# Self-attention written as functions of one tile: values projected once, the value bias folded into the output bias, x transposed in place

### What does this kernel compute?

```python
x = _layernorm(x + _L0_attn_ref(x, ...), axis=-1)
x = _layernorm(x + _L0_xattn_ref(x, ctx_2048, ...), axis=-1)
x = _layernorm(x + _L0_ffn_ref(x, ...), axis=-1)
x = _layernorm(x + _L1_attn_ref(x, L1_attn_Wq, L1_attn_bq, ...), axis=-1)
x = _layernorm(x + _L1_xattn_ref(32, 64, 256, L1_xattn_w, L1_xattn_u, x, ctx_2048), axis=-1)
x = _layernorm(x + _L1_ffn_ref(x, ...), axis=-1)

def _L1_attn_ref(x, Wq, bq, Wk, bk, Wv, bv, Wo, bo):
    ...
    q = x @ Wq.T + bq
    k = x @ Wk.T + bk
    v = x @ Wv.T + bv
    q = rope(q)
    k = rope(k)
    ...
    scores = jnp.einsum('bgqtd,bgsd->bgqts', q, k) / math.sqrt(QDIM)
    attn = jax.nn.softmax(scores, axis=-1)
    out = jnp.einsum('bgqts,bgsd->bgqtd', attn, v)
    out = out.transpose(0, 3, 1, 2, 4).reshape(b, s, HID)
    return out @ Wo.T + bo
```

### What does the change do?

The block is rewritten as functions of one tile, which each engine calls in an order of its own, over 22 slots (the last lag is 6). The values are projected once per tile (half the matmuls) into one half of a bank, and ScalarE's four copies place them in both halves of the partitions; the doubled transposed `x` and its two copies are gone. TensorE transposes `x` from where it lies. The value bias, multiplied by the output weights, is added to the output bias once at the start, and GpSimd's addition of it in each tile is gone. Scores, values and exponentials are taken one slot later than before; the second half of the rope goes on VectorE one slot later as well. Several small tiles have a second buffer, and the transposed `x` has four. The lines taken out stand in the kernel above; what is new or changed at the core:

```diff
--- before.py
+++ after.py
@@ -1430,18 +1430,11 @@
 def self_operands(nc, ctx, aps):
...
-        ("sb_qk", [2 * D], f32), ("sb_v", [D], f32), ("sb_o", [D], f32), ("scos", [2 * D], f32), ("ssin", [2 * D], f32),
+        ("sb_qk", [2 * D], f32), ("sb_v", [KT], f32), ("sb_o", [D], f32), ("scos", [2 * D], f32), ("ssin", [2 * D], f32),
...
         w_qk, w_v, w_o, b_qk, b_v, b_o, cos, sin, head_rows = operands.dst
-        xs, xT = sb("xs", [P, 2, D]), sb("xT", [P, 2, KT, P])
-        xTd = sb("xTd", [P, 2, KT, 2, 2, S])
+        bv_rows, b_out = sb("bv_rows", [P, KT, P]), sb("b_out", [P, D])
+        xT = sb("xT", [P, 4, KT, P])
...
-        smax, diff = sb("smax", [P, SH]), sb("diff", [P, SH * S])
+        smax, diff = sb("smax", [P, 2, SH]), sb("diff", [P, 2, SH * S])
...
-        exT = sb("exT", [P, HH, P])
-        rden, on, ob = sb("rden", [P, SH]), sb("on", [P, 2, D]), sb("ob", [P, 2, D])
-        oT, xb = sb("oT", [P, KT, P]), sb("xb", [P, 2, D])
+        exT = sb("exT", [P, 2, HH, P])
+        rden, on = sb("rden", [P, 2, SH]), sb("on", [P, 2, D])
+        oT, xb = sb("oT", [P, 2, KT, P]), sb("xb", [P, 2, D])
...
-        LAST_LAG = 5
+        LAST_LAG = 6
+        inside = lambda n: 0 <= n < TILES
...
+
+                pe.wait_ge(s["folded"], 1)
+                for k in range(KT):
+                    ins = nc.tensor.matmul(o_p[:, 0:D], bv_rows[:, k, :], w_o[:, k, :], start=(k == 0), stop=(k == KT - 1))
+                ins.then_inc(s["folded"], 1)
+
+            def transpose_x(n):
...
+
+                if inside(n):
+                    pe.wait_ge(s["xT_ready"], n + 1)
+                    wait_past(pe, s["qkb_ready"], n)
+                    for k in range(KT):
+                        ins = nc.tensor.matmul(qk_p[:, :], xT[:, n % 4, k, :], w_qk[:, k, :], start=(k == 0), stop=(k == KT - 1))
+                    ins.then_inc(s["qk_full"], 1)
...
+
+                if inside(n):
+                    pe.wait_ge(s["xT_ready"], n + 1)
+                    bank_free("vB_ready", "sums_ready")
+                    issued["vB_ready"] += 1
+                    for k in range(KT):
+                        ins = nc.tensor.matmul(v_p[:, 0:D], xT[:, n % 4, k, :], w_v[:, k, :], start=(k == 0), stop=(k == KT - 1))
                     ins.then_inc(s["v_full"], 1)
...
+            def transpose_o(n):
+
+                if inside(n):
+                    pe.wait_ge(s["on_ready"], 2 * n + 2)
+                    bank_free("xT_ready", "oT_ready")
+                    issued["oT_ready"] += 1
+                    for k in range(KT):
+                        ins = nc.tensor.transpose(tr_p[:, k * P:(k + 1) * P], on[:, n % 2, k * P:(k + 1) * P], shared["ident"][:, :])
...
+            for t in range(TILES + LAST_LAG):
+                if t == 1:
+                    fold_bias()
+                scores(t - 3)
+                values(t - 3)
+                transpose_o(t - 5)
+                transpose_qk(t - 2)
+                project_out(t - 5)
+                transpose_x(t)
+                transpose_ex(t - 4)
+                project_qk(t)
+                attend(t - 4)
 
...
+            def keep_xT(n):
+
+                if inside(n):
+                    act.wait_ge(s["xt_full"], n + 1)
+                    wait_past(act, s["qk_full"], n - 3)
+                    wait_past(act, s["v_full"], n - 3)
+                    nc.scalar.copy(xT[:, n % 4, :, :].rearrange("p k n -> p (k n)"), tr_p[:, 0:D]).then_inc(s["xT_ready"], 1)
+
...
+            def keep_v(n):
+
+                if inside(n):
+                    act.wait_ge(s["v_full"], n + 1)
+                    wait_past(act, s["pv_full"], n - 1)
+                    if n == 0:
+                        act.wait_ge(consts, 2)
+                    for bb in range(2):
+                        src = v_p[S * bb:S * (bb + 1), 0:D].rearrange("p (j h n) -> p j h n", h=2, n=SD)
+                        for r in range(2):
+                            ins = nc.scalar.copy(vB[S * r:S * (r + 1), n % 2, bb, :, r, 0:SD], src[:, :, r, :])
+                    ins.then_inc(s["vB_ready"], 1)
+
...
+            for t in range(TILES + LAST_LAG):
+                keep_oT(t - 5)
+                keep_xT(t)
+                keep_exT(t - 4)
+                keep_qT(t - 2)
+                exp(t - 3)
+                keep_v(t - 2)
 
...
+            def turn_cos(n):
+
+                if inside(n):
+                    pool.wait_ge(s["qkb_ready"], n + 1)
+                    nc.gpsimd.tensor_tensor(m1[:, n % 2, :], qkb[:, n % 2, :], cos[:, :], ALU.mult).then_inc(s["m1_ready"], 1)
+
+            def rope(n):
+
+                if inside(n):
+                    pool.wait_ge(s["m1_ready"], n + 1)
+                    pool.wait_ge(s["m_ready"], n + 1)
+                    wait_past(pool, s["qkT_full"], n - 1)
+                    nc.gpsimd.tensor_tensor(qk[:, n % 2, :], m1[:, n % 2, :], m2[:, n % 2, :], ALU.add).then_inc(s["rope_done"], 1)
+
+            def residual(n):
+
+                if inside(n):
+                    if n == 0:
+                        pool.wait_ge(s["folded"], 3)
+                    wait_past(pool, s["sums_ready"], n - 1)
+                    nc.gpsimd.tensor_tensor(xb[:, n % 2, :], X[:, n, :], b_out[:, :], ALU.add).then_inc(s["xb_ready"], 1)
+
+            def norm_scale(n):
+
+                if inside(n):
+                    rstd_step(nc, pool, s["var_ready"], s["rstd_ready"], n, mv[:, n % 2, :, :], 1, shared["neg_half"])
+
+            for t in range(TILES + LAST_LAG):
                 late.on_pool(pool, t)
-
-            every_slot(slot, LAST_LAG)
+                norm_scale(t - 5)
+                turn_cos(t)
...
+            for k in range(KT):
+                ins = nc.vector.tensor_scalar(bv_rows[:, k, :], shared["ones"][:, :], b_v[:, k:k + 1], None, ALU.mult)
+            ins.then_inc(s["folded"], 1)
             dve.wait_ge(consts, 1)
-
...
+            def keep_bias():
+
+                dve.wait_ge(s["folded"], 2)
+                nc.vector.tensor_tensor(b_out[:, :], o_p[:, 0:D], b_o[:, :], ALU.add).then_inc(s["folded"], 1)
+
+            def add_bias(n):
+
+                if inside(n):
+                    dve.wait_ge(s["qk_full"], n + 1)
+                    wait_past(dve, s["rope_done"], n - 1)
+                    nc.vector.tensor_tensor(qkb[:, n % 2, :], qk_p[:, :], b_qk[:, :], ALU.add).then_inc(s["qkb_ready"], 1)
+
+            def turn_sin(n):
+
+                if inside(n):
+                    dve.wait_ge(s["qkb_ready"], n + 1)
+                    v = lambda m: m.rearrange("p (h two n) -> p h two n", two=2, n=SD // 2)
+                    for half in range(2):
+                        ins = nc.vector.tensor_tensor(v(m2[:, n % 2, :])[:, :, half], v(qkb[:, n % 2, :])[:, :, 1 - half],
+                                                      v(sin[:, :])[:, :, half], ALU.mult)
+                    ins.then_inc(s["m_ready"], 1)
+
+            def spread_keys(n):
...
+            def invert(n):
+
+                if inside(n):
+                    dve.wait_ge(s["pv_full"], n + 1)
+                    nc.vector.reciprocal(rden[:, n % 2, :], heads_out[:, :, SD:VW].rearrange("p h a -> p (h a)")).then_inc(s["on_ready"], 1)
+
+            def normalize(n):
+
+                if inside(n):
+                    dve.wait_ge(s["on_ready"], 2 * n + 1)
+                    wait_past(dve, s["ot_full"], n - 1)
+                    nc.vector.tensor_tensor(on[:, n % 2, :].rearrange("p (h n) -> p h n", n=SD), heads_out[:, :, 0:SD],
+                                            rden[:, n % 2, :].rearrange("p (h a) -> p h a", a=1).broadcast_to([P, SH, SD]), ALU.mult)\
+                        .then_inc(s["on_ready"], 1)
...
+            def eps(n):
+
+                if inside(n):
+                    dve.wait_ge(s["counted"], 2 * n + 2)
+                    norm_eps(nc, 1, mv[:, n % 2, :, :]).then_inc(s["var_ready"], 1)
+
...
+            for t in range(TILES + LAST_LAG):
+                if t == 2:
+                    keep_bias()
+                late.on_vector(dve, t)
+                normalize(t - 5)
+                row_max(t - 3)
+                eps(t - 6)
+                subtract_max(t - 3)
+                add_residual(t - 5)
+                count(t - 5)
+                apply(t - 6)
+                spread_keys(t - 2)
+                turn_sin(t - 1)
+                add_bias(t)
+                invert(t - 4)
+                merge(t - 5)
...
     return {"sw_qk": np.concatenate([w["q"], w["k"]], 2), "sw_v": w["v"], "sw_o": w["o"],
-            "sb_qk": rep(np.concatenate([a["L1_attn_bq"], a["L1_attn_bk"]])), "sb_v": rep(a["L1_attn_bv"]), "sb_o": rep(a["L1_attn_bo"])}
+            "sb_qk": rep(np.concatenate([a["L1_attn_bq"], a["L1_attn_bk"]])), "sb_v": a["L1_attn_bv"].reshape(KT, P).T, "sb_o": rep(a["L1_attn_bo"])}
 
 
 
@@ -2220,6 +2361,7 @@
         shared["identb"] = identb
         cross = cross_operands(nc, ctx, aps)
         ternary = TernaryWeights(nc, ctx, aps)
```

(125 more changed lines are left out.)

173 lines of the change are left out of this document (40 added, 133 removed).

### What does the profiler show before the change?

How to read it: one execution, slowest core, us unless ns; L and a number is a source line. 1 busy time by engine, 2 the same in 40 slices (tenths; PEclk the granted TensorE clock), 3 DMA queues, 4 the chain that set the end, 5 groups by cost and what they waited for, 6 DMA issues and landing times. The chain is left out here.

```text
span 1275.2 us, 21102 instructions
## 1 busy us (share of the span) xinstructions
PE 1098.3 (86%) x6866; PEld 650.5 (51%) x6866; DVE 864.0 (68%) x1768; ACT 685.3 (54%) x1327; POOL 496.6 (39%) x480
## 2 busy tenths in 40 slices
PE   7999999999969999999998588874888883199986
PEld 3574564664644554554543366652555552145564
DVE  3536536355328999999997477763677775989662
ACT  3424425434648887888786277772344444345442
POOL 2413404314225455454542266652455563212110
PEclk9999999999979999999999699996899996599999
DMA  9200000000000000000000300000000000000000
GB/s 364 88 1 0 0 0 0 0 0 1 1 17 10 11 4 8 5 7 8 4 5 2 140 1 1 1 2 1 1 1 1 2 1 25 16 9 25 25 17 17
DMA packets 10608, 26.21 MB, mean 21 GB/s; under 512 B 1840, under 2 KB 5040, under 8 KB 10032
## 3 DMA queue, kind: packets, MB, share of 16 engines
q1 hardware_dynamic: 10400, 25.12, 5.4%
q10 hardware_dynamic: 144, 0.26, 0.1%
HBM read 23.28 MB, written 2.10 MB: 20 GB/s over the span
## 5 line engine op out<-in xcount | busy, mean ns | idle before, releaser
L899 DVE TENSOR_REDUCE b_nmax<-b_sp 128x2 f32<-128x512 f32 x256 | 168.8, 682 | 23.6 <-PE b_sp L668 22.9
L808 ACT ACTIVATE b_pt<-b_tp 128x512 f32<-128x512 f32 x256 | 139.1, 595 | 30.8 <-PE b_tp L680 30.7
L418 ACT COPY a_rot<-a_proj 64x512 f32<-64x512 f32 x80 | 46.6, 582 | 149.5 <-PE a_proj L315 138.1
L509 DVE TENSOR_TENSOR a_t<-a_proj,a_cosT 128x512 f32<-128x512 f32 x80 | 55.0, 688 | 102.5 <-ACT a_rot L419 102.4
L480 POOL TENSOR_TENSOR a_qr<-a_t 128x512 f32<-128x512 f32 x64 | 81.2, 1270 | 104.7 <-DVE a_t L510 104.7
L315 PE MATMUL a_proj<-a_xT,a_wq 128*128 (+1 forms) x256 | 119.0, 603 | 3.1 <-DVE a_t L509 3.1
L357 PE MATMUL a_accp<-a_wo,a_og 128*128 128x256 f32 x512 | 116.5, 382 | 0.0
L357 PEld LDWEIGHTS a_accp<-a_wo,a_og 128*128 128x128 f32 x512 | 96.2, 190 | 23.6 <-issue 11.6
L865 POOL TENSOR_TENSOR b_lo_part<-b_hi,b_xlo_rows 128x512 f32<-128x512 bf16 x64 | 67.4, 1054 | 101.5 <-ACT b_hi L793 101.5
L1151 POOL TENSOR_TENSOR c_h<-c_h 128x512 f32<-128x512 f32 x64 | 79.7, 1266 | 43.9 <-DVE c_h L1151 42.6
L668 PE MATMUL b_sp<-b_qks 32*128 32x256 bf16 x512 | 83.5, 273 | 8.0 <-DVE b_nmax L899 6.7
(11 more groups left out here) (237 smaller groups left out, 2379.2 us busy)
## 6 DMA issues: line engine op xcount, KB each, us to landing
w_fw<-in_fw SPq DMA_DIRECT2D x1, 3072.0 KB, 18.2
a_wq<-in_wqT SPq DMA_DIRECT2D x4, 512.0 KB, 8.4
a_wo<-in_woT SPq DMA_DIRECT2D x1, 2048.0 KB, 13.4
X<-in_x SPq DMA_DIRECT2D x1, 2048.0 KB, 19.1
b_cs<-in_ctx SPq DMA_DIRECT2D x16, 128.0 KB, 2.1
e_v<-in_ctxT SPq DMA_DIRECT2D x6, 256.0 KB, 2.8
out<-X SPq DMA_DIRECT2D x3, 512.0 KB, 3.0
f_zq_in<-in_zq_in SPq DMA_DIRECT2D x1, 1408.0 KB, 7.3
```

Source lines behind the costliest of these rows:

```text
L808: nc.scalar.activation(pt[:, j % 2, hh, :, :].rearrange("p k n -> p (k n)"), tp[hh % 2][:, :], ACT.Exp, scale=float(DC) ** -0.5).then_inc( ...
L899: nc.vector.tensor_reduce(nmax[:, j % 2, n, :], sp_[n % 2][:, :].rearrange("p (q n) -> p q n", q=QT), AX.X, ALU.max, negate=True).then_inc ...
```

### What were the times without the change?

| | before |
|---|---|
| time, median of 3 executions | 1281.29 us (1280.98 to 1281.37) |
| the profiled execution, its own time | 1276.69 us |
| its span | 1275.2 us |
| PE / DVE / ACT / POOL busy, share of the span | 86% / 68% / 54% / 39% |
| VectorE's first work in the self-attention block, to its first in the next block | 874.95 to 1069.12 us |
| the 16 additions of the q and k bias (one in each tile), first and last start | 881.20 and 1035.01 us |

### What did the forecast say?

It took a loop through TensorE, VectorE and GpSimd to bound the self-attention block. Full slots 14 to 15 us, first slots 14 and start 2, less 3 to 4 at the end, made about 26 us less: 1255 us, between 1242 and 1268.

### Did it help?

New time over old: 0.9773, so faster.

| | before | after |
|---|---|---|
| time, median of 4 executions | 1281.33 us (1280.98 to 1282.55) | 1252.76 us (1248.92 to 1257.6) |
| ratio to before | | 0.9773, 95% interval 0.9748 to 0.9798 |
| the profiled execution, its span | 1275.2 us | 1255.9 us |
| last norm of the block before, to the first bias addition | 9.33 us | 7.48 us |
| bias additions of tiles 0 to 5 (five slots that fill the pipeline) | 49.45 us | 28.33 us |

The kernel is 28.6 us faster by the medians. The self-attention block alone is 25.8 us shorter: 1.9 at its start, 21.1 in the filling slots, 17.6 in the full ones, and 14.7 given back in the drain. The profiled execution of the changed kernel was the slowest of its four, at 1257.6 us; its last norm of the block before comes at 877.02 us, 5.2 us later than in the profile of before. So the block is compared by its own marks here, not by the spans.

What follows compares the result with a forecast made beforehand.

Steps and rivals of the forecast that it cites:

- What binds the block: Self-attention block: a loop through TensorE, VectorE and GpSimd, not one engine, sets the slot of 10.25 us.
- VectorE's 7.9 us a slot, unchanged: Full slots of self-attention: VectorE's busy time was 7.9 us a slot and would still be 7.9 us.
- The full slot, 8.8 us: Full pipeline of self-attention: a slot falls by 1.45 us to 8.8 us, 14 to 15 us over some ten slots.
- TensorE's own busy time: Full slots of self-attention: TensorE's busy time falls from 8.9 to about 8.0 us a slot.
- The filling slots, 14 us less: First four or five slots: no longer waiting for rope's loop, they shrink from 10 to about 6 or 7 us.
- The end gives back 3 to 4 us: End of the self-attention block: the extra lag slot and the folding cost 3 to 4 us.
- The start, 2 us sooner: Start of the self-attention block: the first tile starts about 2 us sooner.
- The strongest way to the other side: New order: VectorE and TensorE wait in turn, slots stay 10.4 us, extra slot adds 6 us: 1287 us; slower 0.04.

### Why was the prediction right, and where its steps were wrong?

The prediction was 1255 us, 1242 to 1268, and 1252.76 us were measured. The direction and the sum were right. The main step, about what binds, was half wrong, and two terms were mis-sized against each other. That the sum came out is in part luck.

**What binds the block.** It said: one loop through TensorE, VectorE and GpSimd sets the slot of 10.3 us, and taking the copy of `x`, the value bias and the doubled copies out opens it. The step failed in that a second loop was as long. With exactly that work taken out of the kernel before and its order of steps kept (the old order), the full slot went only from 10.44 to 10.23 us and the kernel from 1281 to 1274.3 us. The second loop is VectorE's order: from a tile's bias addition it worked 7.3 us without a gap to the difference of the scores, for which TensorE waited before its next q and k projection. With only the norm's steps (1.1 us) moved behind that difference the kernel took 1281.1 us, no change; with both edits the slot was 9.01 us and the time 1258.6 us. The main cause of the measured gain is that the change shortens both loops at once; shortening either alone gives little or nothing. With both shortened in this way, and the sine products kept apart from GpSimd's work as told next, the old order already took 1254.5 us, against 1252.76 us of the change. The row was there to be read: TensorE's transposes of the exponentials started 0.15 us after the difference ended (969.22 and 969.37 us).

**VectorE's 7.9 us a slot, unchanged.** This failed as well. VectorE's busy time fell from 8.09 to 6.84 us in a slot. 1.09 us of it is that the sine products no longer run at the same time as GpSimd's cosine product: 0.75 instead of 1.84 us for the two. In the old order with the work taken out, making GpSimd start after them brought the slot from 10.23 to 9.15 us, so this overlap lay on the path. It is the second cause of the gain in the full slots, and the prediction did not have it at all.

**The full slot, 8.8 us.** Measured 8.68 us, and 17.6 us in ten slots where 14 to 15 were said. The slot's length was right, for more reasons than were given. Some 1.9 of the 3 us between the sums come from the starting point: 10.25 us is the mean of all fifteen slots, while the full slot took 10.44 us. The work taken out was needed, for the later norm alone gave nothing, but so were the later norm and the sine products apart from GpSimd's. Which part of the work was needed no run tells; with the values still doubled TensorE's work would be about 8.9 us a slot (7.88 and the 1.0 us halved away, an estimate), more than the slot now takes. TensorE's own busy time was 7.88 us of a slot, against 8.0 said. In the old order with work, norm and cosine changed the slot was 8.55 us, so the new order of TensorE's steps is not what gives it.

**The filling slots, 14 us less.** The mechanism was right as far as the trace shows it, and the size too small: 21.1 us less (49.45 to 28.33). In the old order with the work taken out, the norm later and the cosine product after the sine products they took 41.93 us, so 13.6 of the 21.1 us come with the new order and lags. Before, the second tile's q and k projection stood behind the transposes of the first tile's q and k, which waited 4.06 us for the rope. In the trace of after the second tile's q and k projection comes ahead of them; no run took this lag alone. Two things besides are in the 21.1 us that the prediction did not name. TensorE's granted clock over these slots was 0.98, before 0.86: the projections of tiles 1 and 2 took 3.58 and 3.41 us before and 1.98 us each after. And TensorE has less to do there, as scores and values come a slot later (168 recorded matmuls, against 231 in the old order with the same work taken out); this work comes back at the end (291 against 225).

**The end gives back 3 to 4 us.** This term was mis-sized by 11 us: the drain grew from 34.11 to 48.83 us. 6.8 of the 14.7 us come from where GpSimd's two long operations (4.27 and 3.44 us) lie, which meet VectorE's additions on the table (5.47 instead of 0.89 us) and one application of the norm (2.27 instead of 0.40 us); with them two slots later the drain was 41.99 us. The other 7.9 us are about one slot: the last two additions of the residual in the drain lie 8.8 us apart. That it is the extra lag of scores and values was argued from this and not run alone. An extra lag of the norm's steps alone cost only 1.0 us (35.1 against 34.1 us). TensorE's lower clock is not excluded either: it was granted 0.77 over this drain, before 0.89. But in the old order with only the work taken out it was 0.78, and the drain took 34.5 us.

**The start, 2 us sooner.** Measured 1.85 us (9.33 to 7.48), for a term that was given no reason. The copy of `x` is not it: without it, in the old order, the start took 9.04 us. Before, TensorE's first transpose waited for VectorE to fill the values' buffer and started 4.03 us behind the last norm; the changed kernel has no such wait, and it starts after 1.98 us.

Too little in the filling and the full slots (21.1 + 17.6 against 28 to 29 us) and too little given back at the end (14.7 against 3 to 4 us) cancelled: 25.8 us for the block against 26 (the prediction's own terms add up to 26 to 28). The misses of the filling slots and of the end are in part one, as work moved from the one to the other: together they gave 6.4 us where about 10.5 were said. The ten full slots gave 3 us more than was said. That this nearly makes up for the rest is luck. The medians differ by 28.6 us; the 2.7 us between are less than the 8.7 us over which the changed kernel's four executions spread.

The strongest way to the other side, that VectorE and TensorE wait for each other in turn, described one of the two loops that held the kernel before. After, TensorE's transposes of the exponentials have no wait for the difference in the full slots, and its waits there are 0.93 and 0.76 us for ScalarE's copies.

### What carries over to other kernels?

Follow the chain of a steady slot back along every engine's own order, not only along the longest wait: a wait of 1.2 us that ends last can hide another chain that is 0.2 us shorter (10.23 against 10.44 us a slot here), and then an edit that opens one of them gives almost nothing until its partner comes. When a single edit gives nothing, try it together with the edit of the second chain before it is dropped. Where marks in a pipeline are compared, look at how much work lies between them too: a longer lag moves work from the filling slots to the drain. In a drain, ask what the long background work that was put there runs beside; it may cost the critical engine its full length.

### What did the runs show of the hardware?

- VectorE and GpSimd held each other up for whole operations. Two float32 products of 128x256 with both inputs in SBUF took 0.75 us apart and 1.84 us beside a GpSimd product of 128x512; that product took 1.26 us apart and 1.51 us beside them. In one slot of the kernel with only the work taken out GpSimd's product runs from 953.99 to 955.50 us, and VectorE's second one is recorded with 1.50 us and ends 0.28 us after it. The Trainium skill, SBUF — State Buffer, Who interferes with whom, says that a VectorE instruction with two SBUF inputs contends with a GpSimd instruction that reads SBUF, and calls the ports that they share an exclusive lock; the trace agrees.
- The same held for one-input operations from SBUF to SBUF: the additions on the table took 5.47 instead of 0.89 us and ended 0.28 us after GpSimd's operation of 4.27 us; two applications of the norm ended 0.14 and 0.15 us after GpSimd's. Maximum and difference, which read PSUM, took 1.27 to 1.29 us for two in the full slots of all these traces, and the statistics (0.43 us, at 1018.12 us inside GpSimd's 3.44 us) did not slow down either. The same section of the Trainium skill names `tensor_scalar` among the operations that can take the shared ports and says that a VectorE instruction with at most one SBUF input, outside the modes that use both ports, does not contend; the trace agrees with both.
- The Trainium skill, Perfetto Trace Analysis, Identifying the Most-Contended Engine, advises to optimize the engine with the highest occupancy first, and to judge TensorE by its weight loads and not by its matmuls' busy time. By weight loads (11.82 of 20 us) TensorE comes behind VectorE (15.49) in the full slots of before. The runs agree in part: VectorE's order was one of the two chains, but shortening it alone gave a ratio of 1.0002.
